# Dense graph attention: counts fetched in five pieces a block, the target row made by TensorE and two VectorE instructions, the work between passes in pieces

## What was changed

- Counts arrive in five pieces of 5 tiles a block (1024 KB each, in a ring of 8) in place of pieces of 13 and 12 tiles (ring of 3).
- The row: three float32 matmuls (own part, constant, highest) add up in one PSUM tile, and VectorE makes `v_4` from it in two instructions. It stays float32; the cut into three parts and two ScalarE copies are gone, and the rows are spread by float32 matmuls of 4 partitions.
- The multiply by the inverted totals goes from VectorE to GpSimd.
- Between passes: projection in groups of three tiles with one matmul per tile for features and scores, level marks in five pieces.
- Some steps move by a tile or two, among them the totals, ahead of the exponentials of heads 0 to 2.

```diff
-SPLIT = 13
-RING = 3
+PIECE = 5
+RING = 8
+PIECE_SEMS = 4
...
-                for late in range(2):
-                    k = 2 * J + late
+                for i in range(PIECES):
+                    k = PIECES * J + i
                     if k >= RING:
                         sp.wait_ge(ring_used, k - RING + 1)
+                    if k >= PIECE_SEMS:
+                        sp.wait_ge(a_part[k % PIECE_SEMS], piece_in(k - PIECE_SEMS))
+                    sp.dma_start(a_half[k % RING], A_d[a:a + CHB, :, PIECE_W * i:PIECE_W * (i + 1)].rearrange("b p q -> p b q")
+                                 ).then_inc(a_part[k % PIECE_SEMS], 16)
...
+            def shares(J):
+                pool.wait_ge(totals_rdy, 2 * J + 2)
+                pool.tensor_tensor(share, share, total_b, ALU.mult).then_inc(share_rdy, 1)
...
-            def own_row(J):
-                act.wait_ge(lev_ps, 3 * J + 1)
-                nc.scalar.mul(own_4, psR[0:H, :], NEG_SLOPE).then_inc(lead_rdy, 1)
-
-            def middle_part(J):
-                act.wait_ge(near_rdy, 2 * J + 2)
-                nc.scalar.copy(parts[J % 2][32:32 + H, :], mid_4).then_inc(lead_rdy, 1)
...
+                for k in range(NX):
+                    n = min(3, NT - 3 * k)
...
+                    nc.scalar.copy(s_all[:, 0, 3 * k:3 * k + n, :], frm[:, :, D:D + H])
+                    nc.scalar.copy(xs_1[:, 3 * k:3 * k + n, :], frm[:, :, 0:D]).then_inc(xs_rdy, 1)
+                for i in range(PIECES):
+                    at = slice(PIECE * i, PIECE * (i + 1))
+                    act.wait_ge(lev_rdy, 2 * PIECES * g + PIECES_FIRST[i])
+                    nc.scalar.activation(lev[:, at, :, :], lev[:, at, :, :], ACT.Exp, scale=STEEP * 0.6931471805599453).then_inc(lev_in, 1)
...
-            def top_rows(J):
+            def top_rows(g, J):
                 pe.wait_ge(near_rdy, 2 * J + 1)
-                nc.tensor.matmul(psR[0:H, :], of_head, bits, start=True, stop=True).then_inc(lev_ps, 1)
+                to = psR[0:TW_ROWS, :]
+                nc.tensor.matmul(to, of_own[:, g, :], feat[g % 2][:, CH * (J % NCH):CH * (J % NCH + 1)], start=True, stop=False)
+                nc.tensor.matmul(to, of_low[0:1, :], ones_row[0:1, :], start=False, stop=False)
+                nc.tensor.matmul(to, of_top, bits, start=False, stop=True).then_inc(lev_ps, 1)
...
-                nc.tensor.matmul(psR, to_all[0:96, h, :], parts[J % 2][0:96, :], start=True, stop=True).then_inc(row_ps, 1)
+                nc.tensor.matmul(psR, to_all[:, h, :], v_4, start=True, stop=True).then_inc(row_ps, 1)
...
-                    nc.tensor.matmul(psY[t % 2][:, 0:D], feat[g % 2][:, P * t:P * t + P], w_att[:, g, 0:D], start=True, stop=True)
-                    nc.tensor.matmul(psH[:, H * t:H * t + H], feat[g % 2][:, P * t:P * t + P], w_att[:, g, D:D + H],
-                                     start=True, stop=True).then_inc(xs_ps, 1)
+                    ins = nc.tensor.matmul(psY[k % 2][:, (t % 3) * (D + H):(t % 3 + 1) * (D + H)], feat[g % 2][:, P * t:P * t + P],
+                                           w_att[:, g, 0:D + H], start=True, stop=True)
...
             def near(J):
-                dve.wait_ge(lev_ps, 3 * J + 3)
-                dve.wait_ge(lead_rdy, 2 * J + 1)
-                link(v.tensor_scalar(m_4, psR[0:H, :], ends_4[:, 3:4], ends_4[:, 5:6], ALU.mult, ALU.add))
-                link(v.tensor_tensor(v_4, m_4, own_4, ALU.add))
-                link(v.tensor_scalar(v_4, v_4, 0.0, NEG_SLOPE * DEEPEST, ALU.max, ALU.min))
-                link(v.tensor_tensor(v_4, v_4, m_4, ALU.subtract))
-
-            def cut_row(J):
-                high = parts[J % 2][0:H, :]
-                link(v.tensor_copy(high, v_4))
-                link(v.tensor_tensor(m_4, v_4, high, ALU.subtract))
-                link(v.tensor_copy(mid_4, m_4))
-                v.tensor_tensor(parts[J % 2][64:64 + H, :], m_4, mid_4, ALU.subtract).then_inc(near_rdy, 1)
+                dve.wait_ge(lev_ps, 2 * J + 2)
+                link(v.tensor_scalar(m_4, psR[32:32 + H, :], 0.0, NEG_SLOPE * DEEPEST, ALU.max, ALU.min))
+                v.tensor_tensor(v_4, m_4, psR[0:H, :], ALU.subtract).then_inc(near_rdy, 1)
...
-            def divide(J):
-                dve.wait_ge(totals_rdy, J + 1)
-                link(v.reciprocal(total_b, total_b))
-                v.tensor_tensor(share, share, total_b, ALU.mult).then_inc(share_rdy, 1)
+            def invert(J):
+                dve.wait_ge(totals_rdy, 2 * J + 1)
+                v.reciprocal(total_b, total_b).then_inc(totals_rdy, 1)
```

More of the change, by code:

```diff
@@ L113, in build @@
     CHB = CH // W
-    HALF_W = SPLIT * W
+    PIECE_W = PIECE * W
+    PIECES = NT // PIECE
+    ROWS_IN = (0, 1, 3, 2)
+    NX = -(-NT // 3)
+    PIECES_FIRST = (1, 2, 4, 6, 8)
+    PIECES_LAST = (3, 5, 7, 9, 10)
     NH = 3 * NCH
@@ L300, in build @@
         since = Z[:]
-        a_half = [words(z * CHB * HALF_W, CHB * HALF_W).rearrange("p (b q) -> p b q", q=HALF_W) for z in range(RING)]
-        a_high = [words(z * CHB * HALF_W, CHB * HALF_W).bitcast(BF16).rearrange("p (b q two) -> p b q two", q=HALF_W, two=2)
+        a_half = [words(z * CHB * PIECE_W, CHB * PIECE_W).rearrange("p (b q) -> p b q", q=PIECE_W) for z in range(RING)]
+        a_high = [words(z * CHB * PIECE_W, CHB * PIECE_W).bitcast(BF16).rearrange("p (b q two) -> p b q two", q=PIECE_W, two=2)
                   for z in range(RING)]
@@ L316, in build @@
         row_8 = [[words(ROWV + (8 + 2 * z + h) * CH, CH) for h in range(2)] for z in range(2)]
[L317 to L320, removed]
+        EPS_AT = 3 * NT * H
+        of_eps = apart[:, EPS_AT:EPS_AT + P]
+        ones_row = apart[:, EPS_AT + P:EPS_AT + P + CH]
+        SEL = EPS_AT + P + CH
+        TW_ROWS = 32 + H
+        to_all = lane_s[0:H, :, :]
+        to_near = apart[0:H, SEL:SEL + 2 * P].rearrange("p (h k) -> p h k", h=2)
+        of_top = apart[:, SEL + 2 * P:SEL + 2 * P + TW_ROWS]
+        of_low = apart[:, SEL + 2 * P + TW_ROWS:SEL + 2 * P + 2 * TW_ROWS]
+        of_own = apart[:, SEL + 2 * P + 2 * TW_ROWS:SEL + 2 * P + 5 * TW_ROWS].rearrange("p (l k) -> p l k", l=3)
         level = apart[:, 2 * LANE - LEVELS:2 * LANE]
-        assert SEL + H * P <= 2 * LANE - LEVELS - 7 * H
+        assert SEL + 2 * P + 5 * TW_ROWS <= 2 * LANE - LEVELS - 7 * H
         of_head = apart[:, 2 * LANE - LEVELS - H:2 * LANE - LEVELS]
@@ L351, in bank_free, with piece_of, piece_in @@
             return H * (at // H) + WEIGH_AT[BANK_ORDER[at % H]] if at >= 0 else 0
-        def half_of(J, t):
-            late = int(t >= SPLIT)
-            return (2 * J + late) % RING, t - SPLIT * late
+        def piece_of(J, t):
+            return PIECES * J + t // PIECE
+        def piece_in(k):
+            return 16 * (k // PIECE_SEMS + 1 + (k % PIECE_SEMS < PARTS - 1))
         def counts_of(J, t):
-            z, k = half_of(J, t)
-            return a_half[z][:, :, W * k:W * k + W]
+            k = t % PIECE
+            return a_half[piece_of(J, t) % RING][:, :, W * k:W * k + W]
         def marks_of(J, t):
-            z, k = half_of(J, t)
-            return a_high[z][:, :, W * k:W * k + W, 1]
+            k = t % PIECE
+            return a_high[piece_of(J, t) % RING][:, :, W * k:W * k + W, 1]
         is_src = [a.bitcast(BF16).rearrange("p (t e) -> p t e", t=NT)
@@ L433, in build @@
         a_in = [sem(f"a_in{z}") for z in range(2)]
-        a_part = [sem(f"a_part{i}") for i in range(max(PARTS - 1, RING))]
+        a_part = [sem(f"a_part{i}") for i in range(max(PARTS - 1, PIECE_SEMS))]
         part_sum = sem("part_sum")
@@ L736, in _ @@
                                    ALU.add).then_inc(bent_p, 1)
+                if J % NCH and t == 4:
+                    shares(J - 1)
+                if J % NCH == NCH - 1 and t == NT - 1:
+                    shares(J)
             pool.wait_ge(table_out, 16 * NB)
@@ L918, in _ @@
             for g in range(3):
[L919 to L925, removed]
+                for k in range(NX):
+                    n = min(3, NT - 3 * k)
+                    if g == 0:
+                        for b in range(7):
+                            if 4 * b // 3 == k:
+                                keep_batch(1, b)
+                    act.wait_ge(xs_ps, NX * g + k + 1)
+                    frm = psY[k % 2][:, 0:3 * (D + H)].rearrange("p (t w) -> p t w", t=3)[:, 0:n, :]
+                    nc.scalar.copy(s_all[:, 0, 3 * k:3 * k + n, :], frm[:, :, D:D + H])
[4 more added lines that the diff above has]
+                    nc.scalar.activation(lev[:, at, :, :], lev[:, at, :, :], ACT.Exp, scale=STEEP * 0.6931471805599453).then_inc(lev_in, 1)
                 for c in range(NCH):
@@ L928, in _ @@
                     if c == 0:
-                        own_row(J)
-                        middle_part(J)
-                        for h in range(H):
+                        for h in ROWS_IN:
                             near_row(J, h)
@@ L941, in _ @@
```

(75 more changed lines are left out.)

69 lines of the change are left out of this document (30 added, 39 removed).

## The program it belongs to

```python
def _gat_layer(h, src, dst, Ws, Wd, a_s, a_d, bias):        # H = 4 heads, C = 32
    xs = (h @ Ws).reshape(N, H, C)
    xd = (h @ Wd).reshape(N, H, C)
    alpha_s = jnp.sum(xs * a_s, axis=-1)
    alpha_d = jnp.sum(xd * a_d, axis=-1)
    e = jax.nn.leaky_relu(alpha_s[src] + alpha_d[dst], 0.2)
    emax = jax.ops.segment_max(e, dst, num_segments=N)
    ex = jnp.exp(e - emax[dst])
    denom = jax.ops.segment_sum(ex, dst, num_segments=N)
    alpha = ex / (denom[dst] + EPS)
    return jax.ops.segment_sum(xs[src] * alpha[:, :, None], dst, num_segments=N) + bias
for i in range(3):
    h = _gat_layer(h, src, dst, Ws[i], Wd[i], att_s[i], att_d[i], b[i])
    if i < 2: h = relu(h)
```

## The kernel as it stood

| | |
|---|---|
| time, median of 3 | 4754.59 us (4748.15 to 4755.33) |
| the profiled execution | 4748.57 us, span 4746.7 us |
| VectorE / ScalarE / TensorE / GpSimd busy, whole span | 77% / 68% / 70% / 39% |
| busy in the 100 us from 1184 on (one block): VectorE / ScalarE / TensorE / GpSimd | 89.43 / 84.67 / 55.00 / 48.27 us |
| in a plain tile (1314.21 to 1317.35) | 6 VectorE instructions of the chain in 3.14 us |
| ScalarE in the same stretch | 6 instructions begin between 1314.58 and 1317.72, 3.14 us |
| L1876 to L1887, from begin to end in the block at 1251 us | 5.75 us (1251.16 to 1256.91) |
| the same eight at the start of a pass | 4.26 us (1712.64 to 1716.90) |
| L1869 and L1870 | 0.49 and 0.37 us |
| last VectorE tile of a pass ends, first of the next begins | 1663.56, 1726.87 |
| projection, L1315 and L1316 | 1670.11 to 1691.62 |
| L1279, four spread rows in one block | 385 ns each |
| L1272, one float32 row at the start of a pass | 0.85 us |
| DMA share from 1184 to 1284 | 18% of 16 engines, 56 GB/s |

### Its profile

The page is one execution under the profiler, slowest core; times in us unless marked ns, Lnnn a source line. Parts: engine busy times, 40 slices in busy tenths (PEclk is TensorE's granted clock), DMA queues, the critical chain, the costliest instruction groups (busy, mean ns, idle before and its releaser), DMA issues.

```text
span 4746.7 us, 68862 instructions
## 1 busy us (share of the span) xinstructions
PE 3341.2 (70%) x20934; PEld 1593.7 (34%) x20934; DVE 3664.5 (77%) x8187; ACT 3213.9 (68%) x7531; POOL 1872.2 (39%) x1368
## 2 busy tenths in 40 slices
PE   6999888655555555555555555555699999958799
PEld 3444345211111121111112111111476777735444
DVE  8999978688889969889996988999677777764211
ACT  5888711688888868888886888888566676754100
POOL 0000031344444524444542444445377777761000
PEclk8999987788888878888887888888799999978899
DMA  4444474011112111111211112120377777661665
GB/s 156 158 155 155 154 278 149 21 44 62 48 44 65 44 44 44 48 63 44 65 44 44 44 44 66 44 65 1 102 237 237 237 241 237 232 219 37 242 239 208
DMA packets 387514, 552.88 MB, mean 116 GB/s; under 512 B 23781, under 2 KB 358021, under 8 KB 386922
## 3 DMA queue, kind: packets, MB, share of 16 engines
q1 hardware_dynamic: 358114, 494.48, 29.9%
q0 software_dynamic: 23024, 48.93, 3.9%
q10 hardware_dynamic: 6040, 5.35, 0.4%
HBM read 352.81 MB, written 195.86 MB: 116 GB/s over the span
## 4 chain that ended last, share of the span: by engine, by line
DVE 45%; PE 17%; ACT 10%; DMA 7%; issue 6%; POOL 2%; SPq 1%; DVEq 0%; ACTq 0%; POOLq 0%
DVE big L1897 11%; DVE big L1905 11%; DVE pick L1905 11%; PE quad L1139 7%; DMA src_bc<-pe_src_d 4%; DVE big L2020 3%; ACT quad L914 2%; DMA big<-table_d,src_win 2%; POOL big L752 2%; PE psL L1296 2%; PE psZ L1299 2%; PE quad L1471 1%; DVE lane_x L1911 1%; ACT hT L1007 1%; ACT pick L905 1%
## 5 line engine op out<-in xcount | busy, mean ns | idle before, releaser
L735 POOL TENSOR_TENSOR pick<-pick,big 128x800 f32<-128x800 f32 x600 | 1132.9, 1888 | 1413.0 <-ACT pick L905 1413.0
L1296 PE MATMUL psL<-pick,big 128*32 128x400 f32 x2400 | 620.0, 600 | 898.2 <-DVE big L1905 897.8
L914 ACT ACTIVATE quad<-big,keep 128x400 f32<-128x400 f32 x1200 | 674.2, 582 | 188.1 <-DVE big L1897 188.0
L1905 DVE SCALAR_TENSOR_TENSOR big<-quad,big 128x400 f32<-128x400 f32 x1200 | 660.2, 570 | 161.5 <-ACT quad L914 150.9
L905 ACT ACTIVATE pick<-big,keep 128x400 f32<-128x400 f32 x1200 | 737.4, 615 | 66.9 <-PE psZ L1299 66.4
L752 POOL DMA_INDIRECT big<-table_d,src_win x672 | 643.3, 957 | 275.7 <-issue 187.7
L1905 DVE SCALAR_TENSOR_TENSOR pick<-quad,big 128x400 f32<-128x400 f32 x1200 | 682.9, 569 | 67.1 <-ACT quad L914 64.3
L914 ACT ACTIVATE quad<-pick,keep 128x400 f32<-128x400 f32 x1200 | 702.3, 585 | 5.9 <-POOL pick L735 5.9
L1296 PE MATMUL psL<-big 128*32 128x400 f32 x2400 | 619.7, 600 | 0.0
L1299 PE MATMUL psZ<-pick,ones 128*32 128x400 f32 x2400 | 588.9, 573 | 0.0
L1299 PE MATMUL psZ<-big,ones 128*32 128x400 f32 x2400 | 588.5, 573 | 0.0
(11 more groups left out here) (366 smaller groups left out, 6761.3 us busy)
## 6 DMA issues: line engine op xcount, KB each, us to landing
big<-A_d SPq DMA_DIRECT2D x17, 6400.0 KB, 19.7
rows_d<-big SPq DMA_DIRECT2D x112, 896.0 KB
A_d<-big SPq DMA_DIRECT2D x396, 200.0 KB, 1.9
big<-A_d SPq DMA_DIRECT2D x24, 2600.0 KB, 9.8
big<-A_d SPq DMA_DIRECT2D x24, 2400.0 KB, 9.8
big<-A_d SPq DMA_DIRECT2D x32, 1600.0 KB, 11.5
big<-table_d,src_win POOLq DMA_INDIRECT x672
src_bc<-pe_src_d SPq DMA_DIRECT2D x56, 64.0 KB, 6.1
```

Source lines behind the costliest of these rows:

```text
L735: pool.tensor_tensor(soft_2[n % A_SLOTS], soft_2[n % A_SLOTS], row_2[J % 2], ALU.add).then_inc(bent_p, 1)
L914: nc.scalar.activation(bank(n, h), soft(n, h), ACT.Exp, bias=s_all[:, 2, n % NT, h:h + 1]).then_inc(soft_rdy, 1)
L1296: nc.tensor.matmul(acc[0][C * h:C * h + C, 0:CH], xs_1[:, t, C * h:C * h + C], soft(n, h), start=(t == 0), stop=(t == NT - 1))
L1905: v.scalar_tensor_tensor(soft(n, h).rearrange("p (b w) -> p b w", w=W), bank(n, h).rearrange("p (b w) -> p b w", w=W), CAP, a, ALU.min, AL ...
```

## Timing with the edit

The kernel now needs 5.4% less time.

| | before | after |
|---|---|---|
| median | 4754.13 us (4 runs, 4748.15 to 4755.33) | 4498.28 us (4 runs, 4484.46 to 4511.29) |
| profiled execution, span | 4746.7 us | 4482.3 us |

The ratio is 0.9464, 95% interval 0.9434 to 0.9493. The four executions of the kernel after spread over 27 us, and the kernel before, timed again beside the experiments, had medians of 4749.8 and 4755.3 us; so a difference between an experiment and the kernel after is good to some 10 us.

A forecast was written before the change was run, and what follows sets the result against it. VectorE and ScalarE together were taken to bound the kernel inside a pass, a serial chain between passes. Blocks save 130 us (6.2 in each of 21), passes 30: 4755 - 160 = 4595 us, range 4560 to 4655.

The forecast's parts named there:

- VectorE's work: Inside a block: the row's eight VectorE instructions become two, 4.5 us; the multiply by inverted totals goes to GpSimd, 1.5 us.
- The rest bubbles: Inside a block: of 21 us beyond the tiles, VectorE's extras are 12, ScalarE's about 5.6, the remainder bubbles.
- The give-back inside a block: Inside a block: 6.2 of 7.0 us expected, as float32 rows cost TensorE more and ScalarE begins to set the pace.
- Two ScalarE copies: Inside a block: ScalarE loses two copies, 1.0 us, counted as on the chain.
- Between passes: In the serial chain between passes: 10 us a pass saved, 30 us in three.
- the levels in pieces: Between passes: the levels now overlap in pieces, saving about 5 us.
- VectorE's row: Between passes: the row loses 3 us.
- the lost ScalarE copy: Between passes: the row loses one copy, 0.5 us.
- the projection: Between passes: the projection, 21.5 us, loses its separate score matmul, about 5 us.
- The give-back was larger too: Between passes: three float32 matmuls in place of one, float32 spreads and small VectorE steps give back about 3.5 us.
- The transfers: Counts' transfers inside a block: shorter runs, but DMA engines only 18% busy, so nothing counted.
- a wait of 8 us a block: Inside a block: late pieces and slower float32 rows outweigh the gain, ending near 4775 us; chance of slower 0.04.

## Review

### Why the prediction was too low

**Main cause.** The kernel gained 256 us and not 160 because VectorE's waiting inside the attention blocks fell together with its work. In the first pass a block fell from 99.6 to 88.7 us, 10.9 us where 6.2 were forecast: VectorE's busy time fell by 6.5 us and its idle time by 4.3 us, from 11.2 to 6.9. Over all three passes it was 10.35 us a block, 3.9 of them idle time. In 21 blocks that is 217 us where 130 were forecast; the three starts of a pass gave 47 where 30 were. The idle time was the part left out. It fell because two groups of steps moved: put back alone, they cost 67 and 53 us again.

**VectorE's work: right.** The forecast took 4.5 us a block for the row of four values per target (eight instructions to two) and 1.5 us for the multiply by the inverted totals that went to GpSimd. With six VectorE instructions put back alone, VectorE was busy 4.44 us longer a block and the kernel took 4582.5 us, 84 more than the 4498.3 us of the change. With the multiply undone as well, and the new order of the steps, busy time rose by 5.96 us.

**Where the slow instruction came from.** One of the eight took 1.97 us on average, though its like took 0.57 us. In the trace of before it stands beside an addition on GpSimd and ends at 1254.90, 0.42 us after it:

```profile
1252.78 2.12 DVE L1879 TENSOR_TENSOR Z<-Z,lane_x 4x400 f32<-4x400 f32 x1
```

```profile
1252.50 1.98 POOL L735 TENSOR_TENSOR pick<-pick,big 128x800 f32<-128x800 f32 x1 [1.72 <-ACT pick L905]
```

At the start of a pass, with GpSimd idle, it takes 0.57 us. It reads two operands from SBUF; its successor reads one from PSUM and takes 0.56 us. The multiply that left VectorE also read two from SBUF; it took 1.67 us beside GpSimd's addition and 0.59 us at the end of a pass. The Trainium skill, SBUF — State Buffer, section "Who interferes with whom", says that a VectorE instruction with two SBUF inputs contends with a GpSimd instruction that reads SBUF; the trace agrees, with 2.12 us beside GpSimd's addition and 0.57 us without.

**"The rest bubbles": the step that failed.** The forecast split the 21 us a block beyond its tiles into 12 of VectorE's extras, 5.6 of ScalarE's and bubbles, that is 3.4, and then counted only the instructions that vanish, as if bubbles stayed whatever the order of the steps. The split was off too: VectorE was busy 88.4 us a block, 9.9 more than the 78.5 of 25 plain tiles, and idle for 11.2. Two parts of the change remove no instruction and took waiting away:

- The tiles at which the next row is made. With these put back alone the kernel took 4565.0 us, 67 more, with the same busy time and 3.1 us a block more VectorE idle. ScalarE waits for rows that TensorE has not yet spread over the partitions, 3.8 and 1.9 us in one block; with the new order it does not.
- The totals of the block before, which ScalarE now copies ahead of three exponentials and not behind them. With this put back alone it took 4551.5 us, 53 more, and 3.5 us a block more idle. TensorE may not start the new block's sums before the copies, and ScalarE may not write its next buffer before the sums; it waited 4.14 us against 2.08. So 2.1 us are this wait. The rest is a second wait, 3.2 us in three of six blocks, of VectorE for the two float32 rows that TensorE spreads for VectorE's heads; why it came up there was not looked into.

With these two, the six instructions and the multiply all undone, the kernel took 4782.7 us, 13.7 us a block more than with the change. That is more than the 10.9 us gained, so nothing else in the change shortened a block on balance.

**The give-back inside a block: far too small.** The forecast left 0.8 us of its 7.0 for float32 rows and ScalarE's pace. With the four parts undone a block was 102.5 us against 99.6 before, so the remainder of the change costs 2.9 us net. One term of it is isolated: TensorE's product that starts a block's totals took 1.69 us in float32 and, before the change, 0.51 us in bf16, both at a granted clock of 0.50, the lower level. Put back in bf16 alone it made the kernel 4465.8 us, 33 less, 1.45 us a block; in that run the product and the sums behind it also ran at the full clock, so the saving is not the product's length alone. The rest was not isolated; the spreading of float32 rows, 0.93 us a row against 0.39 inside a block, is argued from the traces. So is a wait that the trace of before has in no block: in the longer blocks of the kernel after (91.4 us, for one) VectorE waits 3.2 us for the two float32 rows of its own heads. Two ScalarE copies, forecast at 1.0 us, are gone too: ScalarE's busy time fell from 83.6 to 82.6 us a block, but what that is worth in time was not measured by itself. ScalarE is now busy slightly longer than VectorE (81.9), and neither fills the 88.7 us.

**Between passes: right in kind, short by half.** The forecast was 10 us a pass; the gap between the tiles of the first two went from 63.3 to 47.9 us, 15.4 less. Three terms were close: the levels in pieces gave 5.8 us (5 forecast), VectorE's row 3.1 (3), the lost ScalarE copy 0.6 (0.5). Why the levels gave no more is in the trace: the level matmuls take 5.9 us after as before and nearly cover VectorE's pieces, so only the 8.5 us ahead of them could shrink. The mis-sized term is the projection, 12.7 us and not 5. I had priced the dropped score product at its own 0.22 us a tile. It also loaded a full set of 128 x 128 float32 weights for 4 columns, and weight loads filled the projection: 100 in 21.4 us of 21.6, after 49 in 8.5 us of 9.0. With the two products back alone the projection took 21.5 us again and the kernel 4523.9 us, 26 more. The clock is part of it: it stood at 0.50 of 2.4 GHz, the lower level, with two products, where a load took 214 ns, and at 0.66 with one, where it took 174. For 49 loads the difference is about 2.0 us of the 12.7. The Trainium skill, TensorE: Matmul & The Clock Gate, section "LDWEIGHTS (loading the stationary operand)", says that a load's time goes by the columns of the weights; the trace of before agrees: both products load 128 columns, and the pair of loads took the same time ahead of the one with 128 moving columns (L1315) and the one with 4 (L1316).

```profile
1671.77 0.55 PEld L1315 LDWEIGHTS quad<-w_att,big 128*128 128x128 f32 x2
1672.20 0.55 PEld L1316 LDWEIGHTS psH<-w_att,big 128*128 128x128 f32 x2
```

The give-back was larger too, 6.7 us where 3.5 were forecast: 0.5 ahead of the projection, 0.8 in VectorE's small steps, 1.6 in the row's matmuls, 3.7 in spreading and 0.1 in the level matmuls. A float32 spread took up to 1.71 us and the bf16 one 0.53, both at a granted clock of 0.50.

**The transfers: right as far as the trace shows.** The counts' runs became shorter: packets under 512 B rose from 23,781 to 408,933 and the DMA share of a block from 0.17 to 0.25. The forecast counted nothing for that, and named a wait of 8 us a block as the way to a slower kernel. (Its 4775 us is not quite its own sum: 8 us in each of 21 blocks on top of 4595 make 4763.) VectorE waited in the six blocks of the first pass for ScalarE, for itself and, briefly, for TensorE:

```profile
DVE pick L1917 <- ACT quad L928: 18.9, 12, 2.1
DVE big L1917 <- ACT quad L928: 15.0, 30, 0.7
DVE big L1917 <- DVE big L1917: 3.9, 18, 0.2
DVE big L1909 <- PE quad L1300: 2.1, 6, 0.4
```

A piece of 1000 KB landed in a median 5.7 us. The five pieces were not undone by themselves.

**A theory that fell afterwards.** Before the experiments I took the long row for the cause of the waiting: VectorE stops for 5.75 us, ScalarE fills its banks and idles. ScalarE did idle (7.9 us in one block with the six instructions back, 3.3 without), yet VectorE's idle time did not rise: 6.88 us a block in both traces in the first pass, and 6.4 against 6.9 over all three. An engine that idles and catches up before it is needed costs nothing.

### What to carry to other kernels

Where two engines are nearly balanced, sum not only the instructions that go but also the idle time of the busiest engine over one period, and ask of each wait in it whether the change moves its producer earlier. A small step between blocks (a copy of totals, a product that starts an accumulator) can sit on a loop through three engines: look where the next buffer's release comes from. And price a small matmul with its weight load; folding four columns into the neighbouring product took a tile of the projection from 0.85 to 0.36 us here.

### What was not expected of the hardware

- Put back one at a time, the six VectorE instructions, the old tiles of the row's steps and the late copy of the totals added 4.4, 3.2 and 3.7 us a block in the first pass (3.9, 3.6 and 3.2 over all three). With 1.5 us for the multiply that makes 12.9 (12.3), and the run with all four undone showed 13.7 in both. So the parts cost about 1 us more together than one by one; which waits that is was not looked into.
- The kernel after is less even than before. In the first pass its blocks are 88.72 to 88.76 us, in the second 86.70 to 91.44, in the third 86.67 to 92.85; before, the first pass had 98.91 to 100.48 and the second 98.93 to 98.97. The length goes with TensorE's granted clock (third figure from the end of a window), while the busy times of VectorE, ScalarE and GpSimd stay:

```profile
1978.44:2065.14 86.70, 56.38 (x445) 15.54 (x445) 81.91 (x157) 82.54 (x160) 48.16 (x27) 0.94 0.25 60
1235.36:1324.10 88.74, 60.34 (x445) 16.31 (x445) 81.86 (x157) 82.61 (x160) 48.15 (x27) 0.88 0.25 59
2154.31:2245.75 91.44, 62.01 (x445) 16.91 (x445) 81.98 (x156) 82.94 (x160) 48.13 (x27) 0.87 0.24 57
2900.28:2993.13 92.85, 65.31 (x445) 17.58 (x445) 82.04 (x157) 83.00 (x160) 48.15 (x27) 0.83 0.10 23
```

What differs is the waiting for TensorE. ScalarE waited 2.6 us for TensorE's sums in the block of 88.74 us, where those at its start ran at 0.50, and 0.7 us in the one of 86.70. In the block of 91.44 us VectorE waited 3.2 us more for the two rows of its heads. That the spread of the four runs (4484 to 4511 us, before over 7) comes from the same is likely and not shown.
- The float32 product of one partition by 128 columns (1 x 400 moving) took 1.69 us at the start of a block, as long as the spread of a row, which has four partitions (1.71 us); the granted clock was 0.50 in both.
